# Softmax denominators from ones columns in the values, spread by a selector product

**Profiler page.** How to read it: one execution, slowest core, us unless ns; L and a number is a source line. 1 busy time by engine, 2 the same in 40 slices (tenths; PEclk the granted TensorE clock), 3 DMA queues, 4 the chain that set the end, 5 groups by cost and what they waited for, 6 DMA issues and landing times.

```text
span 304.7 us, 8389 instructions
## 1 busy us (share of the span) xinstructions
PE 243.1 (80%) x3576; PEld 168.4 (55%) x3576; DVE 186.8 (61%) x419; ACT 95.3 (31%) x175; POOL 42.5 (14%) x36
## 2 busy tenths in 40 slices
PE   0045799999999335588989898898989879689995
PEld 0044334877777123355656575666657556466675
DVE  2045299700000799558787977888888999784201
ACT  3032685000000322123515252432515233625650
POOL 5000199600000019300000000000000000030100
PEclk9999799999999857589999999999999999857999
DMA  7990000000000000021202011120202011000011
GB/s 202 238 357 26 2 2 0 2 4 3 4 2 2 0 0 0 15 56 29 62 11 61 15 46 38 31 53 23 58 8 51 21 44 40 4 3 1 2 52 52
DMA packets 13279, 12.33 MB, mean 40 GB/s; under 512 B 5904, under 2 KB 12704, under 8 KB 12992
## 3 DMA queue, kind: packets, MB, share of 16 engines
q1 hardware_dynamic: 11504, 9.34, 11.3%
q0 software_dynamic: 400, 1.77, 2.7%
q10 hardware_dynamic: 1344, 0.76, 1.0%
HBM read 7.35 MB, written 0.79 MB: 27 GB/s over the span
## 4 chain that ended last, share of the span: by engine, by line
PE 55%; DVE 21%; DMA 9%; issue 7%; ACT 4%; SPq 3%; ACTq 0%; DVEq 0%
PE bank L590 7%; PE bank L598 7%; PE bank L577 6%; DMA ow_sb<-in_ow 5%; DVE nm L946 4%; PE bank L661 4%; PE bank L685 4%; PE bank L707 4%; PE bank L785 3%; PE bank L725 3%; SPq L339 3%; PE bank L687 3%; DMA km<-kc 3%; DVE den L968 3%; DVE xn L911 3%
## 5 line engine op out<-in xcount | busy, mean ns | idle before, releaser
L946 DVE TENSOR_REDUCE nm<-bank 128x2 f32<-128x352 f32 x96 | 46.3, 518 | 11.6 <-PE bank L687 10.7
L479 ACT ACTIVATE prob<-prob 128x512 f32<-128x512 f32 x48 | 29.8, 628 | 45.7 <-DVE prob L936 45.7
L687 PE MATMUL bank<-km,qc 128*128 128x352 f32 x96 | 40.2, 444 | 0.0
L936 DVE TENSOR_TENSOR prob<-bank,biask 128x512 f32<-128x512 f32 x48 | 32.2, 685 | 6.7 <-PE bank L707 6.0
L685 PE MATMUL bank<-biasq,identb 128*128 128x352 bf16 x96 | 30.9, 322 | 5.5 <-DVE nm L946 3.1
L661 PE MATMUL bank<-xi,wqk_sb 128*96 128x256 f32 x96 | 28.8, 431 | 4.9 <-DVE kc L958 3.5
L707 PE MATMUL bank<-qm,kc 128*128 128x320 f32 (+1 forms) x144 | 27.0, 307 | 2.4 <-DMA qm<-nmT 2.0
L890 DVE TENSOR_TENSOR uh<-uh,bank 128x512 f32<-128x512 f32 x6 | 4.1, 687 | 35.4 <-PE bank L598 35.4
L707 PEld LDWEIGHTS bank<-qm,kc 128*128 128x128 f32 x144 | 21.8, 198 | 5.9 <-DMA qm<-nmT 2.2
L725 PE MATMUL bank<-prob,vaug 128*32 128x32 f32 (+2 forms) x1152 | 23.7, 215 | 0.0
L397 POOL COPY xi<-xT 96x256 f32<-96x256 f32 (+1 forms) x8 | 3.1, 396 | 141.0 <-PE bank L670 85.8
(11 more groups left out here) (106 smaller groups left out, 354.7 us busy)
## 6 DMA issues: line engine op xcount, KB each, us to landing
qm<-qc SPq DMA_DIRECT2D x32, 72.0 KB
biask<-in_bias_score SPq DMA_DIRECT2D x1, 1536.0 KB, 8.1
km<-kc SPq DMA_DIRECT2D x32, 48.0 KB
biasq<-in_bias_max POOLq DMA_DIRECT2D x1, 1056.0 KB, 12.7
x<-in_x SPq DMA_DIRECT2D x4, 192.0 KB, 6.2
x_sb<-in_x SPq DMA_DIRECT2D x4, 192.0 KB, 12.7
km<-kc SPq DMA_DIRECT2D x32, 24.0 KB
out<-x SPq DMA_DIRECT2D x4, 192.0 KB, 2.1
```

The source lines that it names most:

```text
L479: act.activation(prob[u % 3][:, :, :], prob[u % 3][:, :, :], ACT.Exp).then_inc(p_done, 1)
L687: pe.matmul(ps, qc[1 - p][:, g, f * P:(f + 1) * P], km[1 - p][:, g, n:n + 2, k0:k0 + QB_KEYS], start=False, stop=True).then_inc(max_ready, 1)
L936: nc.vector.tensor_tensor(prob[u % 3][:, :, :], p_s[u % 2][:, :].rearrange("p (i q) -> p i q", i=HG), biask[:, HG * g:HG * g + HG, f * P:( ...
L946: nc.vector.tensor_reduce(nm[:, n:n + 2, f], p_max[m % 2][:, 0:2 * QB_KEYS].rearrange("p (n k) -> p n k", n=2), AX_X, ALU.max).then_inc(ma ...
```

**Old kernel.**

| | before |
|---|---|
| median of 3 runs (lowest to highest), us | 306.62 (305.62 to 307.18) |
| profiled execution, us | 306.58 |
| its span, us | 304.7 |
| TensorE matmul busy, us | 243.1 (80%) |
| VectorE busy, us | 186.8 (61%) |
| ScalarE busy, us | 95.3 (31%) |
| L728, ones products, busy, us | 20.8 (384 instructions) |
| L725, values products, busy, us | 23.7 (1152 instructions) |
| chain that ended last | PE 55%, VectorE 21%, DMA 9%, issue 7%, ScalarE 4% |

**Reference program.**

```python
scores = jnp.einsum('bnhwd,bnhwkd->bnhwk', q, k_nb) + bias[None]
attn = jax.nn.softmax(scores, axis=-1)
out = jnp.einsum('bnhwk,bnhwkd->bnhwd', attn, v_nb)
out = out.transpose(0, 2, 3, 1, 4).reshape(B, H, W, C)
return out @ w_proj + b_proj
```

**Modification.** The column 24 + g of each head's 32 columns in `vaug` is set to one, so that the values product of group g leaves the sum of the probabilities in row 24 + g of the head's block of 32 rows, and the products with blocks of ones go. When the three groups of a half are done, ScalarE copies the half's 128 x 128 outcome to `weighted` in SBUF, and one product of TensorE with a 128 x 128 selector writes the matching sum to every row. VectorE takes its reciprocal and multiplies it with `weighted` in place of PSUM. The copy of half 0 stands between the exponentials of units 3 and 4, its product at the end of unit 3, and its division one unit later than before, behind the last two maxima. The copy of half 1 stands behind the copies into `vaug`, and its product behind the values projection.

```diff
+            def ones_columns(p):
+                for g in range(GROUPS):
+                    last = nc.gpsimd.memset(vaug[p][:, :, HG * g:HG * g + HG, GROUPS * HD + g:GROUPS * HD + g + 1], 1.0)
+                return last
...
+            pool.wait_ge(s_init, 3)
+            ones_columns(0).then_inc(s_init, 1)
...
+                def weigh(f):
+                    if bb is not None:
+                        act.wait_ge(pv_done, UNITS * bb + GROUPS * (f + 1))
+                        wait(act, sums_ready, 2 * bb + f - 1)
+                        act.activation(weighted[:, f * P:(f + 1) * P], p_o[f][:, PO], ACT.Copy).then_inc(weighted_done, 1)
...
                         gained(c, s_lt, V_LN1G, V_LN1B, s_lte)
+                weigh(0)
                 exp(4)
                 exp(5)
...
                     last.then_inc(v_done, 1)
+                weigh(1)
...
                     for n, (j, _, h0, h1) in enumerate(HALF_BLOCKS[f]):
                         q = slice((h0 - f * HALF) * W, (h1 - f * HALF) * W)
                         for i in range(HG):
-                            pe.matmul(p_o[f][32 * i:32 * i + 32, q], vaug[p][:, j, HG * g + i, :],
-                                      prob[u % 3][:, i, q], start=(g == 0 and n == 0), stop=False)
-                    for i in range(HG):
-                        mm = pe.matmul(p_o[f][32 * i:32 * i + 32, PS], cst[:, K_ONES + 32 * g:K_ONES + 32 * g + 32],
-                                       prob[u % 3][:, i, :], start=False, stop=(g == GROUPS - 1))
+                            mm = pe.matmul(p_o[f][32 * i:32 * i + 32, q], vaug[p][:, j, HG * g + i, :],
+                                           prob[u % 3][:, i, q], start=(g == 0 and n == 0), stop=(g == GROUPS - 1),
+                                           skip_group_check=True)
                     mm.then_inc(pv_done, 1)
+
+                def sums(b, f):
+
+                    if b is None:
+                        return
+                    pe.wait_ge(weighted_done, 2 * b + f + 1)
+                    pe.matmul(p_o[f][:, PS], cst[:, K_ONES:K_ONES + P], weighted[:, f * P:(f + 1) * P],
+                              start=True, stop=True).then_inc(sums_ready, 1)
...
+                    if u == 3:
+                        sums(bb, 0)
                     if u == 4:
                         output(bb, 0)
                 project_v()
+                sums(bb, 1)
...
                 def divided(f):
                     if bb is None:
                         return
-                    dve.wait_ge(pv_done, UNITS * bb + GROUPS * (f + 1))
+                    dve.wait_ge(sums_ready, 2 * bb + f + 1)
                     q = slice(f * P, (f + 1) * P)
                     nc.vector.reciprocal(den[:, q], p_o[f][:, PS]).then_inc(den_done, 1)
                     dve.wait_ge(den_done, 2 * bb + f + 1)
-                    nc.vector.tensor_tensor(att[:, q], p_o[f][:, PO], den[:, q], ALU.mult).then_inc(on_done, 1)
+                    nc.vector.tensor_tensor(att[:, q], weighted[:, q], den[:, q], ALU.mult).then_inc(on_done, 1)
...
-                    if u == UNITS // 2:
+                    if u == UNITS // 2 + 1:
                         divided(0)
...
-    for g in range(GROUPS):
-        c[:, K_ONES + 32 * g + HD * g:K_ONES + 32 * g + (HD * (g + 1) if g < GROUPS - 1 else 32)] = 1.0
+    to = np.arange(P)
+    c[to // 32 * 32 + GROUPS * HD + np.minimum(to % 32 // HD, GROUPS - 1), K_ONES + to] = 1.0
```

More of the change, by code:

```diff
@@ L84 @@
 K_ONES = K_EPS + 2
-K_COLS = K_ONES + GROUPS * 32
+K_COLS = K_ONES + P
 R_BO, R_BPROJ, R_B2 = range(3)
@@ L162, in build @@
         den = sb("den", [P, IMG])
+        weighted = sb("weighted", [P, IMG])
         att = sb("att", [P, IMG])
@@ L226, in build @@
         pv_done = sem("pv_done")
+        weighted_done = sem("weighted_done")
+        sums_ready = sem("sums_ready")
         den_done = sem("den_done")
@@ L343, in body @@
                     if is_turn(bp, 0) or is_turn(bp, 1):
-                        sp.wait_ge(s_init, (2, 5)[bp])
+                        sp.wait_ge(s_init, (2, 6)[bp])
                     masked(km[p], kc[p], slice(0, GROUPS - 1), km_ready)
@@ L383, in later_parts @@
                 nc.gpsimd.memset(vaug[1][:, :, :, :], 0.0).then_inc(s_init, 1)
+                pool.wait_ge(s_init, 7)
+                ones_columns(1).then_inc(s_init, 1)
                 pool.wait_ge(s_x1, CHUNKS)
@@ L512, in body @@
                     if is_turn(bp, 0) or is_turn(bp, 1):
-                        act.wait_ge(s_init, (3, 6)[bp])
+                        act.wait_ge(s_init, (4, 8)[bp])
                     wait(act, pv_done, UNITS * (bp - 1))
```

**Predicted.** The prediction took TensorE to bound more than half of each image, VectorE only its end. 306.6 us plus 3.6 for six turns minus 1.5 for the last two images gave about 308.6 us, between 303.8 and 311.5.

**Outcome.** Run time went up by 8.0%.

| | before | after |
|---|---|---|
| median, us (runs) | 306.9 (4 runs, 305.62 to 308.31) | 331.43 (4 runs, 330.57 to 331.98) |
| ratio, 95% interval | | 1.0796 (1.074 to 1.0851) |
| span of the profiled execution, us | 304.7 | 329.8 |
| TensorE instructions | 3576 | 3224 |

The change is 8% slower, 24.5 us, with 352 matmul instructions fewer. Three lines of the page after: busy time, TensorE's busy tenths and its granted clock in 40 slices.

The account below looks back on a forecast made before the run.

Parts of the forecast that it names:

- The wait at the turn: At the image's turn, scores wait for copy and selector product, starting 1.55 us later; net +0.6 us an image, +3.6 for six.
- The removed ones products: Attention loop, units 5, 0, 1 and 2: four products of 0.23 us leave TensorE's chain, giving back 0.92 us an image.
- The division one unit later: Units 3 and 4, beside VectorE's stretch: only the order of the division and two maxima changes, counted as nothing.
- The clock: TensorE's granted clock in the attention loop: the prediction has no term for it.
- The last images: Last two images: twelve ones products, 2.8 us, against some 1.3 us of copy, selector product and later division, leaving 1.5 us.
- The rival named in the prediction: The turn's wait falls into TensorE's later idle time, so removed products count: 303 us; chance of faster 0.22.

**Why the prediction was wrong.**

The prediction was 308.6 us, slower by the wait at the image's turn, with a range up to 311.5. The measured time is 331.43. The sign was right, and of the steps the wait at the turn nearly so; four others failed. (The terms, 306.6 + 3.6 - 1.5, add up to 308.7.)

**The main cause.** The new places of the copy and of the division put two waits into TensorE's stream for each image, 1.40 us for the division of half 0 and 0.95 to 1.04 us for the copy of half 1, and between them TensorE's granted clock fell in most images. With those two instructions moved, and all the new work kept, the kernel took 312.98 us in place of 331.43. With useless products in both waits, so that TensorE waited no less but wasn't idle, it took 320.09, and the clock stayed at 1.00 from 150 to 250 us. Per image: 17.11 us before, 18.62 with the waits at full clock, 20.30 with the waits and the falling clock. Over five images that is 7.6 us of waits and 8.4 us of clock; 8.5 us more lie in the tail.

1. *The wait at the turn* (scores 1.55 us later, counted in full for every image): the mechanism was right, and the delay nearly. The selector product needs a ScalarE copy that stood behind three copies which need the values projection, and from the projection's start to the next scores it became 2.55 us from 1.14, 1.41 more. The image grew by less: with the division moved back and only this wait left, images at full clock took 18.1 to 18.3 us, against 17.25 with both waits gone, about 1.0 us.

2. *The removed ones products* (0.92 us an image given back): mis-sized. They were priced by their length on the chain of waits, 0.23 us for each of four. With them left out of the kernel before, and nothing put in, an image took 16.90 us against 17.11. One part of the error is that the chain was read at a single turn, the one at 227 us. At another turn of the kernel before it goes by the transfers of the masked keys, and TensorE's projection isn't on it:

```profile
160.19 3.00 DMA km<-kc
163.24 0.32 PE bank L685
```

Only at two of the five turns from 158 to 228 us the values projection is on the chain, and in the five images from 160 to 245 us the ones products are on it 15 times, three an image: 0.69 us. The other part is that a piece on the chain is worth its length only up to the next chain; that this is here VectorE's work and the transfers is what the waits suggest, no run took it apart.

3. *The division one unit later* (counted as nothing): wrong. Behind two more maxima it ends so late that TensorE, which has run through the values products by then, stands for 1.40 us at the output product of that half. The prediction weighed VectorE's sum of work, which is unchanged, and not when TensorE needs the outcome. With the turn's wait away and this one left an image took 17.86 us in the mean, with both away 17.25. At full clock the difference is small, 17.2 to 17.6 us against 17.25; the one image of the five in which the clock fell took 19.5.

4. *The clock* (not in the sum): missing. In the kernel before TensorE was granted 1.00 from 136 to 264 us, its 2.4 GHz. In the change it fell to 0.50, its 1.2 GHz, in four of six images, each time 1.2 to 2.0 us after TensorE had stood for the division, so a values projection took 2.19 and 2.45 us in place of 1.35. The Trainium skill, in "Perfetto Trace Analysis", section "Matmul Optimizations", says that the engine "dynamically scales power based on utilization, so it's important that matmuls execute back-to-back in batches". The trace agrees: 0.74 from 190 to 210 us in the change, 1.00 with the useless products in the same waits.

5. *The last images* (1.5 us given back): wrong in sign, 8.5 us lost. In the last image the copy met other neighbours than in the loop: it stood behind activations that wait for transposes, so the MLP began 7.44 us after the last values products, not 4.42 (3.0 us). The MLP then ran its first part at 0.50 (2.8 us more to the end), and the last two images took 2.7 us longer, in part at 0.50 as well. With the copy ahead of the activations in that image the product behind it still stood behind the transposes; the tail, from the second division of the sixth image to the end, shrank by 1.75 us in the trace, and the time, 310.31 us, can't be told from the 312.98 with the two moves alone. How these last 3 to 4 us come off stays open.

The rival named in the prediction, that the wait falls into time in which TensorE idles anyway, so that the time is 303 us, is refuted: with the clock kept up by useless products an image was still 1.5 us longer. It holds for a part, as of the 1.41 us at the turn some 0.4 were hidden.

**What to carry to other kernels.**

Where a result is handed on through one more engine, look up what stands ahead of each of the new steps in that engine's order, and at what time the next engine needs it; a sum of busy times doesn't show either. Do this for the first and last passes of a pipeline on their own, since other work stands beside the same instruction there. And price a new TensorE wait twice, once by its length and once by the clock: here two waits of some 2.4 us together made an image 1.5 us longer at full clock, and the lower clock made it 1.7 us longer still.

**What the runs showed that was not expected.**

In the six images of the change that have a projection of a later image at their turn the longest of TensorE's two waits was 1.41 us by its matmul rows; even so the granted clock went from 1.00 to 0.50 in four of them, between the two waits, and in the other two the same waits left it at 1.00. The Trainium skill's page "TensorE: Matmul & The Clock Gate", section "Loop structure matters more than you think", shows a long transfer wait between matmuls as what lets the engine go cold; here two short waits on ScalarE and VectorE did, and 11 products without a use for each image, put into them (five of them held TensorE for 1.15 us), made the whole kernel 11 us faster.
